# Six local-attention layers as 24 batch phases, with each feed-forward part spread over the next phase

## What was changed

All six layers become one stream of 24 phases, one for each batch of each layer, of 16 steps each. The attention pipeline runs on from phase to phase and from layer to layer. The feed-forward part of phase f-1 is cut into single products and operations, which stand between the attention operations of steps 7 to 15 of phase f and steps 0 to 3 of phase f+1. All its products use one PSUM bank (BF), so each is read out before the next; the gate products are first copied to SBUF (fgc), and the three Gelus run together in step 15, between two table loads. The transposed probabilities move from the bank that BF takes to the free half of bank BS + 1. The weights of queries, keys and values are loaded a group at a time in each phase instead of once for each layer, and the other weights once for each phase; the scaled rotation tables are computed in each phase. The loop's body has 16 steps instead of 4.

```diff
-        def layers(eng, step, before=None, after=None):
-            with eng.Fori(0, DEPTH) as l:
-                if before:
-                    before(l)
-                for it in range(PRE):
-                    for s in range(NT):
-                        step(l, it, s)
-                with eng.Fori(PRE, PASSES) as it:
-                    for s in range(NT):
-                        step(l, it, s)
-                for s in range(LAST):
-                    step(l, PASSES + s // NT, s % NT)
-                if after:
-                    after(l)
...
+        def phases(eng, step):
+            for f in range(2):
+                for s in range(STEPS):
+                    step(f, s)
+            with eng.Fori(2, PHASES - 1) as f:
+                for s in range(STEPS):
+                    step(f, s)
+            for f in range(PHASES - 1, PHASES + 1):
+                for s in range(STEPS):
+                    step(f, s)
+            for s in range(4):
+                step(PHASES + 1, s)
...
+            def load_qkv(f, g):
+                sp.dma_start(wqkv[:, g], t["wqkv"][f // B, :, g]).then_inc(w_in[g], 16)
...
+            def gate(f, r):
+                if r == 0:
+                    pe.wait_ge(w1_in, 16 * f)
+                    pe.wait_ge(ff_h, f)
                 else:
+                    pe.wait_ge(ff_gc, FK * (f - 1) + r)
+                pe.matmul(PS[0:FR[r], BF, :], w1[:, FF + r * P:FF + r * P + FR[r]], fh[:],
+                          start=True, stop=True).then_inc(ff_mm, 1)
...
+            def second(f):
+                pe.wait_ge(w2_in, 32 * f)
+                pe.wait_ge(ff_a, FK * f)
+                for r in range(FK):
+                    mm = pe.matmul(PS[:, BF, :], w2[0:FR[r], r, :], fa[0:FR[r], r, :],
+                                   start=(r == 0), stop=(r == FK - 1))
+                mm.then_inc(ff_mm, 1)
+
+            def feed(f, s):
+                if fed(f - 2):
+                    if s in (0, 1):
+                        value(f - 1, s + 1)
+                    if s == 2:
+                        second(f - 1)
+                if fed(f - 1):
+                    if s == 7:
+                        mean(f)
+                    if s == 9:
+                        var(f)
+                    if s in (12, 13, 14):
+                        gate(f, s - 12)
+                    if s == 15:
+                        value(f, 0)
+
+            def step(f, s):
+                if had(f, s):
+                    project_qk(f, s)
+                if had(f, s - 2):
+                    rotated_T(f, s - 2)
+                if had(f, s - 3):
+                    probs_T(f, s - 3)
+                if had(f, s):
+                    project_v(f, s)
+                if had(f, s - LAST) and (s - LAST) % 2:
+                    output(f, s - LAST)
+                feed(f, s)
+                if had(f, s - 4):
+                    outputs_T(f, s - 4)
+                if had(f, s - 2):
+                    scores(f, s - 2)
+                if had(f, s - 3):
+                    times_v(f, s - 3)
...
+            def gate_out(f, r):
+                act.wait_ge(ff_mm, mms(f, GATE + r))
+                act.activation(fgc[0:FR[r], r, :], PS[0:FR[r], BF, :], ACT.Copy).then_inc(ff_gc, 1)
+
+            def gelus(f):
+                for r in range(FK):
+                    act.wait_ge(ff_gc, FK * (f - 1) + r + 1)
+                    act.activation(fg[0:FR[r], r, :], fgc[0:FR[r], r, :], ACT.Gelu,
+                                   bias=ffp[0:FR[r], FK + r:FK + r + 1]).then_inc(ff_g, 1)
                 exp_ln_table(nc)
...
+            def feed(f, s):
+                if fed(f - 1):
+                    if s == 8:
+                        centred_square(f)
+                    if s == 9:
+                        rstd(f)
+                    if s == 11:
+                        normed(f)
+                    if s in (12, 13, 14):
+                        gate_out(f, s - 12)
+                    if s == 15:
+                        gelus(f)
...
+            def step(f, s):
+                if had(f, s):
+                    rotate(f, s)
+                if s == 10 and fed(f - 1):
+                    scaled_centred(f)
...
+            def feed(f, s):
+                if s == 0 and had(f, s):
+                    scale_tables(f)
+                if fed(f - 2):
+                    if s < FK:
+                        gated(f - 1, s)
+                    if s == FK:
+                        new_state(f - 1)
+                if fed(f - 1):
+                    if s == 8:
+                        centre(f)
+                    if s == 10:
+                        refine(f)
+                    if s == 11:
+                        scale(f)
+
+            def step(f, s):
+                if had(f, s - 4):
+                    normalise(f, s - 4)
+                feed(f, s)
+                if had(f, s):
+                    square_sums(f, s)
+                    cosines(f, s)
+                    sines(f, s)
+                if had(f, s - LAST) and (s - LAST) % 2:
+                    add_output(f, s - LAST)
+                if had(f, s - 2):
+                    maxima(f, s - 2)
+                    less_maxima(f, s - 2)
```

More of the change, by code:

```diff
@@ L590, in local_layers @@
         oT = sb("oT", [P, HP, L])
[L591 to L600, removed]
+        fx = sb("fx", [P, L])
+        fc = sb("fc", [P, L])
+        fsq = sb("fsq", [P, L])
+        flv = sb("flv", [P, L])
+        frs = sb("frs", [P, L])
+        fvr = sb("fvr", [P, L])
+        fvrr = sb("fvrr", [P, L])
+        fu = sb("fu", [P, L])
+        fn = sb("fn", [P, L])
+        fh = sb("fh", [P, L])
+        fgc = sb("fgc", [P, FK, L])
         fg = sb("fg", [P, FK, L])
@@ L605, in local_layers @@
         zeroed = sem("b_zeroed")
-        masks = sem("masks")
         xst_in = [sem(f"xst_in{i}") for i in range(NT)]
-        w_in = sem("w_in")
-        wo_in = sem("wo_in")
-        ffw_in = sem("ffw_in")
+        w_in = [sem(f"w_in{g}") for g in range(NG)]
+        qkg_in = sem("qkg_in")
+        wo_in = [sem(f"wo_in{k}") for k in range(2)]
+        w1_in = sem("w1_in")
+        w2_in = sem("w2_in")
         scaled = sem("scaled")
@@ L641, in local_layers @@
         att_done = sem("att_done")
-        ff_x = [sem(f"ff_x{b}") for b in range(B)]
-        ff_mean = sem("ff_mean")
+        ff_x = sem("ff_x")
+        ff_mm = sem("ff_mm")
         ff_c = sem("ff_c")
         ff_sq = sem("ff_sq")
-        ff_var = sem("ff_var")
         ff_lv = sem("ff_lv")
@@ L688, in units, with at @@
[L688 to L698, removed]
-        SHIFTS = (16 * 2 * NW, 16 * (2 * NW - 2))
+        SHIFTS = (16 * 2 * NW, 16 * (2 * NW - 2))
+        def at(f, s):
+            n = f * STEPS + (s + 1)
+            return min(n, TOTAL) if isinstance(f, int) else n
@@ new lines, in had, with pairs, passes, fed @@
+        def had(f, s):
+            return not isinstance(f, int) or 0 <= f * STEPS + s < TOTAL
+        def pairs(f, s):
+            return f * (STEPS // 2) + (s + 1) // 2
+        def passes(f, s):
+            return f * NG + s // NT
+        def fed(f):
+            return not isinstance(f, int) or 0 <= f < PHASES
+        MEAN, VAR, GATE, VALUE, SECOND = 1, 2, 3, 3 + FK, 3 + 2 * FK
+        def mms(f, n):
+            return (f - 1) * SECOND + n
+        def batch(f, s):
+            return (f + (s // STEPS) % B) % B
@@ L712, in load_x, with spread_v @@
                 sp.dma_start(xst[HALF:P, tile, :], X[HALF:P, b, lo:lo + P]).then_inc(xst_in[tile], 16)
-            def spread_v(l, w, tile):
+            def spread_v(f, s):
+                tile = s % NT
                 t0 = tile - 1
-                sp.wait_ge(v_out, units(l, w, tile))
-                if not first(w, tile, NT):
+                sp.wait_ge(v_out, at(f, s))
+                if had(f, s - NT):
                     sp.sem_inc(passed)
-                    sp.wait_ge(pv_mm, units(l, w, tile) - NT)
+                    sp.wait_ge(pv_mm, at(f, s - NT))
                 sp.sem_inc(passed)
@@ L748, in batch @@
[L748 to L761, removed]
@@ L763, in _, with load_wo @@
-            HALF = D // 2
[L764 to L783, removed]
+            def load_wo(f, g):
+                if had(f, NT * (g - 2)):
+                    sp.wait_ge(wo_mm, pairs(f, NT * (g - 1) - 1))
+                    sp.sem_inc(passed)
+                sp.dma_start(wog[:, g % 2], t["wo"][f // B, g]).then_inc(wo_in[g % 2], 16)
@@ new lines, in load_w2, with load_ff @@
+            def load_w2(f):
+                if fed(f - 2):
+                    sp.wait_ge(ff_done, B + (f - 1))
+                    sp.sem_inc(passed)
+                sp.dma_start(ffp[:], t["ffp"][(f - 1) // B]).then_inc(w2_in, 16)
+                sp.dma_start(w2[:], t["w2"][(f - 1) // B]).then_inc(w2_in, 16)
+            def load_ff(f):
+                b = batch(f, -STEPS)
+                sp.wait_ge(att_done, pairs(f, -1))
+                sp.sem_inc(passed)
```

(231 more changed lines are left out.)

371 lines of the change are left out of this document (96 added, 275 removed).

## The computation

```python
def attn_layer(x, Wqkv, qs, ksc, Wo):
    q, k, v = split(x @ Wqkv)                     # 16 heads of 64
    q, k = l2norm(q) * qs, l2norm(k) * ksc
    q = q * cos * scale + rotate_half(q) * sin * scale
    k = k * cos / scale + rotate_half(k) * sin / scale
    return local_attention(q, k, v) @ Wo          # windows of 32: own and the one before

def ffn_layer(x, g, bln, W1, b1, W2, b2):         # inner width 341
    xn = (x - mean(x)) / sqrt(var(x) + 1e-05) * g + bln
    a, gate = split(xn @ W1 + b1)
    return a * gelu(gate) @ W2 + b2

for l in range(6):
    x = x + attn_layer(shift_tokens(x), ...)
    x = x + ffn_layer(shift_tokens(x), ...)
```

## Where the time went without the edit

| | before |
|---|---|
| median of 3 runs | 3059.05 us (3054.24 to 3065.96) |
| profiled execution, own time | 3067.18 us |
| profiled execution, span | 3065.4 us |
| granted TensorE clock, mean | 0.95 |
| PE busy | 2542.9 us (83%) |
| PE weight loads busy | 1565.6 us (51%) |
| DVE busy | 2044.6 us (67%) |
| ACT busy | 1543.9 us (50%) |
| POOL busy | 1041.3 us (34%) |

### Profiler output for the unedited kernel

How to read it: one execution, slowest core, us unless ns; L and a number is a source line. 1 busy time by engine, 2 the same in 40 slices (tenths; PEclk the granted TensorE clock), 3 DMA queues, 4 the chain that set the end, 5 groups by cost and what they waited for, 6 DMA issues and landing times. The chain is left out here.

```text
span 3065.4 us, 94257 instructions
## 1 busy us (share of the span) xinstructions
PE 2542.9 (83%) x34392; PEld 1565.6 (51%) x34392; DVE 2044.6 (67%) x4548; ACT 1543.9 (50%) x3884; POOL 1041.3 (34%) x1263
## 2 busy tenths in 40 slices
PE   6677658888888888888888888888888886897897
PEld 3233225665466645665466645666366643453543
DVE  3655557777677757777677757776677754564655
ACT  3323226665466645665466645665466653353443
POOL 1111015554255515554355525554255520000000
PEclk9888879999999989999999999999999988999999
DMA  1000012222122212222122222222122210000000
GB/s 54 0 0 0 0 43 55 51 56 72 36 55 52 56 54 57 53 52 70 39 56 53 52 61 52 54 54 57 54 52 56 52 37 25 1 3 3 0 3 3
DMA packets 207901, 121.43 MB, mean 40 GB/s; under 512 B 32752, under 2 KB 201328, under 8 KB 206768
## 3 DMA queue, kind: packets, MB, share of 16 engines
q1 hardware_dynamic: 207792, 119.97, 15.6%
HBM read 32.73 MB, written 1.05 MB: 11 GB/s over the span
## 5 line engine op out<-in xcount | busy, mean ns | idle before, releaser
L1096 POOL TENSOR_TENSOR qka<-qkc,qks 128x512 f32<-128x512 f32 x384 | 486.6, 1267 | 894.9 <-DVE qks L1144 892.0
L795 PE MATMUL PS<-wqkv,xst 128*128 (+1 forms) x768 | 437.4, 652 | 75.4 <-issue 50.5
L1156 DVE TENSOR_REDUCE ssr<-qksq 128x8 f32<-128x512 f32 x384 | 263.4, 686 | 334.0 <-ACT qksq L982 333.2
L1104 POOL TENSOR_TENSOR qkr<-qka,rnc 128x512 f32<-128x512 f32 x384 | 400.4, 1043 | 57.0 <-POOL rnc L1101 0.9
L1023 ACT ACTIVATE pex<-smd 128x256 f32<-128x256 f32 x384 | 160.1, 417 | 384.0 <-DVE smd L1164 384.0
L982 ACT ACTIVATE qksq<-PS 128x512 f32<-128x512 f32 x384 | 229.4, 597 | 217.6 <-PE PS L795 205.7
L803 PEld LDWEIGHTS PS<-ident,qkr 128*128 128x128 f32 x1536 | 193.7, 143 | 212.9 <-issue 197.1
L1144 DVE TENSOR_TENSOR qks<-PS,rs 128x256 f32<-128x256 f32 x768 | 286.6, 415 | 0.0
L873 PE MATMUL PS<-vv,pT 64*32 64x65 f32 x9216 | 216.6, 222 | 81.4 <-DVE XA L1152 67.1
L1137 DVE TENSOR_TENSOR qkc<-PS,rc 128x512 f32<-128x512 f32 x384 | 261.5, 681 | 0.0
L803 PE MATMUL PS<-ident,qkr 128*128 128x128 f32 x1536 | 235.1, 276 | 10.2 <-POOL qkr L1104 10.0
(11 more groups left out here) (248 smaller groups left out, 4813.0 us busy)
## 6 DMA issues: line engine op xcount, KB each, us to landing
vv<-vrow SPq DMA_DIRECT2D x768, 65.0 KB, 2.1
vv<-vrow SPq DMA_DIRECT2D x576, 32.5 KB, 1.9
wog<-in_wo SPq DMA_DIRECT2D x96, 128.0 KB, 2.0
wqkv<-in_wqkv SPq DMA_DIRECT2D x6, 1536.0 KB, 6.0
xst<-X SPq DMA_DIRECT2D x192, 32.0 KB, 1.8
fx<-XA SPq DMA_DIRECT2D x48, 128.0 KB, 2.3
vv<-vrow SPq DMA_DIRECT2D x192, 16.2 KB, 1.8
w<-in_w SPq DMA_DIRECT2D x6, 341.0 KB, 3.9
```

What stands on the lines that cost most here:

```text
L795: pe.matmul(PS[:, BQK[tile % 2], :], xst[:, tile, :], wqkv[:, w % NG, 0:2 * GW], start=True, stop=True).then_inc(qk_mm, 1)
L1096: pool.tensor_tensor(qka[:, slot], qkc[:, slot], qks[:, slot], ALU.add).then_inc(add_done, 1)
L1104: pool.tensor_tensor(qkr[:, slot].rearrange("p a h d -> p (a h) d"), qka[:, slot].rearrange("p a h d -> p (a h) d"), rnc[:, slot].unsqueez ...
L1156: v.tensor_reduce(ssr[:], qksq[:].rearrange("p a h d -> p (a h) d"), AX.X, ALU.add).then_inc(sq_sum, 1)
```

## On the chip

The edit cost 0.66% of the run time.

| | before | after |
|---|---|---|
| median | 3061.51 us (5 runs, 3054.24 to 3065.96) | 3081.93 us (5 runs, 3075.88 to 3087.42) |
| ratio, 95% interval | | 1.0066 (1.0049 to 1.0083) |
| profiled execution, span | 3065.4 us | 3076.7 us |

The kernel is slower by 0.66%, 20 us between the medians; the two profiled executions lie 11 us apart. Forecast was 3003 us, faster; the measured time lies outside the range.

A forecast was written before the change was run, and what follows sets the result against it. The layers' step stream was taken to set the time, with little room on TensorE: 1693 us of steps + 292 of feed-forward + 45 of tail = 2030 against 2083, a gain of 53; forecast 3003 us, range 2925 to 3075.

The forecast's parts named there:

- a phase's feed-forward work: Feed-forward operations placed in the attention steps: 12.7 us added for each of 23 phases, 292 us in all.
- one tail of 45 us: After the stream's last step: draining and one batch's feed-forward part alone, about 45 us.
- ScalarE's Gelu block: Step 15 on ScalarE: two table loads and three Gelus, together 4.6 us, adding about 3.4 us to each phase.
- The loop turns once in 16 steps instead of four, which may give a little more: Loop returns of the stream: fewer returns may bring a small further gain, given no size.
- added TensorE time: A phase's eleven 512-column products hold TensorE 9.5 us; about 7.3 us counted as added, after waits for ScalarE.
- VectorE's share: Rotation-table scaling and the wait for GpSimd at step 11, estimated at 2 us for each phase.
- the 4.41 that the sum used: Time of one attention step in us, averaged over one layer's steps; 384 steps make the stream's 1693 us.
- The break-even: Feed-forward cost inside the stream at which the change gains nothing: about 15 us for each phase.
- The rival named in the prediction: Each inserted wait stalls the whole in-order pipeline once: 17 us added per phase, about 3105 us; chance of slower 0.16.

## Looking back

### Why the prediction was wrong

It forecast a gain of 53 us because a phase's feed-forward work would cost 12.7 us inside the stream, with one tail of 45 us behind it. Measured, it cost 16.3 us (16.6 in the phases of the loop) and the tail 63. A gap is here the time from one step's cosine product on VectorE to the next one's (gap 7 begins at step 7), and the turn is where a phase passes into the next, gaps 15 and 0. A phase of the loop was some 3.9 us dearer than the sum: 2.5 at the turn, 1.2 by SyncE's order and 0.8 by VectorE, while the other products were 0.7 cheaper.

- **The main cause: the turn of each phase, where the loop's return stops TensorE for 4.4 us.** The prediction priced the turn by ScalarE's Gelu block, 3.4 us, and two products, 0.44 and 0.86, together 4.7 us, and took the returns for a small saving. Measured, the two gaps take 15.9 us instead of 8.7 at the 20 turns with a return, 7.2 us more. Two stalls of the same length fall there together: ScalarE is held 4.5 us by two table loads of 1.28 and three Gelus, and TensorE issues nothing for 4.4 us after the return. Behind either stall TensorE's granted clock fell to 0.56 to 0.66 for some 4 us, though behind the Gelu block not at every turn. Without either stall a turn took 10.4 us, with the Gelu block alone 13.2 to 15.9 (14.4 on average), with a return alone some 16, with both 15.9. So the Gelu block alone costs 4.0 us, not far from the 3.4, and the return 5.5 us, which stood nowhere in the sum. Each stall hides the other: with 14 of the 20 returns taken out the ratio to the kernel before went from 1.0066 to 1.0043, without the table loads to 1.0034, without both to 0.9788, 2996.39 us (an identity stood for the Gelu in the last two). With the table loads and 14 returns gone the loss of 20 us is a gain of 65.
- **"The loop turns once in 16 steps instead of four, which may give a little more" had the wrong sign.** TensorE's wait after a return was 0.57 us with a body of 4 steps, 0.65 with 8 (the kernel before with a longer body, 3053.65 us) and 4.4 with 16. Fewer returns at a higher price gave 87.3 us of waits in place of 50.5. By the counts a step is 80 products and 80 weight loads on TensorE, so some 1280 such instructions in 8 steps and 2560 in 16, and the instruction queue's traffic went from 1.15 MB (4 steps) and 1.36 (8) to 5.06 (16). The Trainium skill, page "Runtime: NRT & Kernel Launch", section "Instruction fetch mechanics", says that a taken branch whose target is no longer held must wait for a DMA fetch, and gives TensorE room for 2048 instructions; the three waits agree with that. The same section also speaks of a window of two pages, 32 KiB or 512 instructions, and with that the short waits after some 640 and 1280 instructions do not agree. That the fetch is the cause is not shown by itself; the bytes and the waits rose together.
- **A wait that the prediction did not have: SyncE's order.** The product of step 7, which takes the mean of the state, was counted as 0.44 us of added TensorE time; gap 7 grew by 1.66. That product waits for two copies of the state, and SyncE issues these behind eight transfers that spread the values over the partitions, which take it 5.6 us. With the copies issued ahead of these transfers gap 7 fell to 4.29 us, from 5.68, and the kernel took 3055.40 us, ratio 0.9984 (0.9973 to 0.9994). So this alone, too, is as large as the whole loss; traffic was not it, since cutting the weight reloads to a few columns, with 25 MB read instead of 73, gained nothing (3085.49 us, ratio 1.0088).
- **VectorE's share, the scaling of the rotation tables and the wait for GpSimd at step 11, was sized at 2 us.** Gaps 9 to 11 alone grew by 3.2 us, 2.8 without the 0.44 of a product. The wait for GpSimd is there as forecast; the refinement of the reciprocal root at step 10, 0.74 + 1.42 us, stood in no term. How the 2.8 us divide between the two was not tested:

```profile
1517.63 0.74 DVE L1214 SCALAR_TENSOR_TENSOR fvr<-PS,epsc,frs 128x512 f32<-128x512 f32 x1
1518.41 1.42 DVE L1216 SCALAR_TENSOR_TENSOR fvrr<-fvr,frs 128x512 f32<-128x512 f32 x1
...
1525.72 0.69 DVE L1221 SCALAR_TENSOR_TENSOR fn<-fvrr,fu 128x512 f32<-128x512 f32 x1 [2.25 <-POOL fu L1145]
```

The table scaling lies at the turn. VectorE waits 3.43 us for ScalarE after it, so the two stalls cover it there; where both are gone, it can be at most the 1.8 us that a turn still takes over 8.7 (5.79 + 4.66 against 8.68). The scaling's second half, and that wait:

```profile
1549.36 0.69 DVE L1170 TENSOR_TENSOR rs<-rots,qkg 128x512 f32<-128x512 f32 x1
...
1554.49 0.69 DVE L1176 TENSOR_REDUCE ssr<-qksq 128x8 f32<-128x512 f32 x1 [3.43 <-ACT qksq L1012]
```

- **The tail was sized at 45 us and is 63.0.** The drain with the feed of the phase before in it takes 26.2 us instead of 16, and one batch alone 36.8 us, where a quarter of the 49 us of four batches is 12.2. Its eleven products share one PSUM bank, and the gate and value products behind the first wait some 0.7 to 0.8 us each for the read-out of the one before. In this stretch TensorE also runs at the lower level of its clock, 0.51 granted, so a product of 512 columns takes 2.07 us instead of the 1.02 in the stream, some 10 us in all. The product in the stream, one in the tail, and the tail's window:

```profile
1545.28 1.02 PE L957 MATMUL PS<-fh,w 128*128 128x512 f32 x2
```

```profile
2541.10 2.07 PE L948 MATMUL PS<-fh,w 128*128 128x512 f32 x2 [0.69 <-ACT fgc L1077]
```

```profile
2527.00:2558.00 31.00, 19.11 (x19) 4.90 (x20) 5.51 (x7) 9.06 (x12) 1.26 (x1) 0.51 0.03 8
```

- **Right:** the products of the steps between (1, 2 and 12 to 14) cost 4.5 us a phase where 5.2 were counted, and the steps without feed or return keep 4.66 and 4.02 us, 4.34 on average instead of the 4.41 that the sum used, 27 us in the forecast's favour.

Together: the stream took 2041.4 us instead of 1985, the tail 63 instead of 45, so 2104.4 instead of 2030. Before, the layers took 2088.9 us, not 2083: the last layer's end took 70.8 us, where the prediction used the first layer's 65.3. The break-even was sharp: 24 phases without feed take 24 x 69.44 = 1666.6 us, so with the tail as it is a phase may add (2088.9 - 1666.6 - 63.0) / 23 = 15.6 us, and it adds (2041.4 - 1666.6) / 23 = 16.3. The rival named in the prediction was the right one in kind (inserted waits stall all in-order engines, 17 us for each phase); its 3105 us was too high because the steps without feed were quicker than the average used (27 us) and the phases added 16.3 us, of which the longer tail (18 us) took back a part.

What stays open: why TensorE waits so much longer after a return to 16 steps, why the clock falls at some turns and not at others after the same wait, and whether the sum of all repairs, the table loads kept, would hold. That was not tried.

### What to carry to other kernels

When serial work is spread into a software pipeline, add it up step by step on every in-order queue, SyncE's included, and look for two stalls at one place: they hide each other, so removing either shows little (7 and 10 us here) and only both together show their price (85 us). Price a loop's return by its body: a longer body was worth 9 us at 8 steps here, and at 16 steps TensorE waited seven times as long after each return. A drained stage is not free time to win: one batch's feed-forward part cost 16.3 us inside the pipeline, and 12.2 (a quarter of 49) outside.

### What the runs showed of the hardware

- After a return to a body of 16 steps TensorE issues nothing for 4.4 us, against 0.57 to 0.65 us for 4 or 8 steps; for 48 steps it was 3.7 to 3.9 us. Not covered by another stall, such a return costs 5.5 us, the slower clock behind it included.
- The clock's fall adds to the price of a stall: after 4.17 us without a product the next one of 128x512 took 2.07 us instead of 1.12, at a granted clock of 0.58. After the same wait of 3.34 us the granted clock was 1.00 at one turn, where gap 0 took 5.36 us, and 0.66 at another, where it took 6.94. The Trainium skill, page "TensorE: Matmul & The Clock Gate", section "Part 1: The HAM clock gate", states that an idle TensorE runs at the lower of its two rates and that the point of the change varies between runs of one kernel. The trace agrees with the first where TensorE had stood for 4.17 us; the difference between the two turns is one within a run, and why it arises is open.
- Two table loads around three Gelus hold ScalarE for 1.28 + 1.97 + 1.28 us. The Trainium skill, page "ScalarE: Activation LUTs", section "What ACT_TABLE_LOAD costs", has 1283 ns for the load, which agrees, and 1380 ns of draining for each switch, which this trace does not show: the load begins 0.02 us after ScalarE's work before it ends, and the first Gelu begins 1.29 us after the load does.
